# Routed experts of a fused transformer kernel: expert weights made the stationary operand through a fixed buffer, and shares and second biases computed behind the tile loop

## The diff under test

The `w1` product gives its result transposed at once: for each tile ScalarE copies the 512 columns of the tile's `w1` to a fixed double buffer `w1_tile`, and TensorE uses its four 128x128 blocks as stationary operands with the transposed rows moving. ScalarE now reads the expert number too. The copy out of the untransposed product (`activate_slots`), the four transposes (`turn_hidden`) and their buffers are gone; transposed rows and results get separate PSUM banks, the order within a step is new and the pipeline is one step shorter. `turn_shares`, the `cwT` copies, `shared_biases` and the gate copies move from ahead of the loop to behind it, on TensorE between `chunk_scores(0)` and `chunk_scores(1)`.

```diff
-    UP, HT, XY = 2, 4, 6
+    UP, XT, Y = 2, 4, 6
-    STEPS = range(-2, SLOT_TILES + 1)
+    STEPS = range(-2, SLOT_TILES)
     # sync, ahead of the load of yg
-        e.wait_ge(z["shares_taken"], 2 * NB + 1)
+        e.wait_ge(z["shares_taken"], 2 * NB)
     # scalar
-        def activate_slots(j):
+        def take_w1(j, v):
+            if j >= 2:
+                e.wait_ge(z["expert_up_done"], j - 1)
+            e.activation(m["w1_tile"][:, j % 2], m["w1"][:, bass.ds(v, F0)], ACT.Copy).then_inc(z["w1_ready"], 1)
+
+        def take_hidden(j):
             e.wait_ge(z["expert_up_done"], j + 1)
-            if j >= 2:
-                e.wait_ge(z["ht_done"], j - 1)
-            e.activation(m["hr"][:, j % 2], m["bank"][:, UP + j % 2, :], ACT.Copy).then_inc(z["hr_ready"], 1)
-
-        def take_hidden(j):
-            e.wait_ge(z["ht_done"], j + 1)
...
-        for s in seqs:
-            e.wait_ge(z["routing_in_psum"], 2 + s + 1)
-            e.activation(m["cwT"]...).then_inc(z["shares_taken"], 1)
...
+        e.wait_ge(z["bias_taken"], 1)
+        e.wait_ge(z["shared_done"], GROUPS)
+        e.wait_ge(z["experts_loaded"], 32)
+        experts = {0: expert(0)}
+        for j in STEPS:
+            if j + 2 < SLOT_TILES:
+                take_w1(j + 2, experts.pop(j + 2))
+                take_slots(j + 2)
+            if 0 <= j + 1 < SLOT_TILES:
+                take_hidden(j + 1)
+            if j + 3 < SLOT_TILES:
+                experts[j + 3] = expert(j + 3)
+            if j >= 0:
+                take_y(j)
+        for s in seqs:
+            e.wait_ge(z["routing_in_psum"], 3 + s + 1)
+            e.activation(m["cwT"]...).then_inc(z["shares_taken"], 1)
         for s in seqs:
             e.wait_ge(z["shared_done"], GROUPS + (s + 1) * GROUPS // NB)
             e.activation(m["gate"]...).then_inc(z["shares_taken"], 1)
-        e.wait_ge(z["shares_taken"], NB + 1)
-        for j in STEPS:
-            if 0 <= j + 1 < SLOT_TILES:
-                activate_slots(j + 1)
-            if j + 2 < SLOT_TILES:
-                take_slots(j + 2)
-            if j >= 1:
-                take_y(j - 1)
-            if 0 <= j < SLOT_TILES:
-                take_hidden(j)
     # tensor
-        def expert_up(j, v):
+        def expert_up(j):
             e.wait_ge(z["xt_ready"], j + 1)
-            if j >= 2:
-                e.wait_ge(z["hr_ready"], j - 1)
-            out = m["bank"][:, UP + j % 2, :]
-            e.matmul(out, m["xt"][:, j % 2], m["w1"][:, bass.ds(v, F0)], start=True, stop=True).then_inc(z["expert_up_done"], 1)
-
-        def turn_hidden(j):
-            e.wait_ge(z["hr_ready"], j + 1)
+            e.wait_ge(z["w1_ready"], j + 1)
             if j >= 2:
                 e.wait_ge(z["ht_ready"], j - 1)
             for f in range(NF):
-                ins = e.transpose(m["bank"][:, HT + j % 2, ...], m["hr"][:, j % 2, ...], m["ident"][:])
-            ins.then_inc(z["ht_done"], 1)
+                ins = e.matmul(m["bank"][:, UP + j % 2, f * P:(f + 1) * P], m["w1_tile"][:, j % 2, f * P:(f + 1) * P], m["xt"][:, j % 2],
+                               start=True, stop=True)
+            ins.then_inc(z["expert_up_done"], 1)
...
         shared(2)
-        e.wait_ge(z["routing_ready"], SHARES)
+        shared(3)
         e.wait_ge(z["b_loaded"], 32)
-        for s in seqs:
-            turn_shares(s)
-        shared(3)
         e.wait_ge(z["routing_ready"], OWNERS)
...
-        e.wait_ge(z["shares_taken"], NB)
-        for g in range(GROUPS):
-            shared_biases(g)
...
         for j in STEPS:
-            if 0 <= j + 1 < SLOT_TILES:
-                expert_up(j + 1, experts[j + 1])
-                if j + 2 < SLOT_TILES:
-                    experts[j + 2] = expert(j + 2)
-            if j >= 1:
-                expert_down(j - 1, experts.pop(j - 1))
             if j + 2 < SLOT_TILES:
                 turn_slots(j + 2)
-            if 0 <= j < SLOT_TILES:
-                turn_hidden(j)
+            if 0 <= j + 1 < SLOT_TILES:
+                expert_up(j + 1)
+            if j >= 0:
+                v = experts.pop(j)
+                if j + 1 < SLOT_TILES:
+                    experts[j + 1] = expert(j + 1)
+                expert_down(j, v)
...
         chunk_scores(e, m, 0)
-        e.wait_ge(z["shares_taken"], 2 * NB + 1)
+        e.wait_ge(z["routing_ready"], SHARES)
+        for s in seqs:
+            turn_shares(s)
+        e.wait_ge(z["shares_taken"], NB)
+        for g in range(GROUPS):
+            shared_biases(g)
+        e.wait_ge(z["shares_taken"], 2 * NB)
         e.wait_ge(z["kbd_ready"], 2)
         chunk_scores(e, m, 1)
```

More of the change, by code:

```diff
@@ L232 @@
     "shared_scaled", "knorm_ready", "spread_v", "scan_in_psum", "scan_ready", "rows_scaled", "scan_even", "scan_odd", "hidden_done",
-    "act_ready", "shared_done", "xt_done", "xt_ready", "expert_up_done", "hr_ready", "ht_done", "ht_ready", "y_done", "y_ready",
-    "kbd_ready", "tails_zeroed", "steps_done", "steps_in_psum", "steps_ready", "shares_taken", "experts_loaded", "ones_ready",
+    "act_ready", "shared_done", "xt_done", "xt_ready", "expert_up_done", "w1_ready", "ht_ready", "y_done", "y_ready",
+    "kbd_ready", "tails_zeroed", "steps_done", "steps_in_psum", "steps_ready", "shares_taken", "bias_taken", "experts_loaded", "ones_ready",
     "normed", "routing_ready", "routing_in_psum", "keys_ready")
@@ L537, in take_slots, with expert @@
                 e.wait_ge(z["expert_up_done"], j - 1)
-            e.activation(m["xt"][:, j % 2], m["bank"][:, XY + (j - 2) % 2, 0:P], ACT.Copy).then_inc(z["xt_ready"], 1)
-        def activate_slots(j):
-            e.wait_ge(z["expert_up_done"], j + 1)
-            if j >= 2:
-                e.wait_ge(z["ht_done"], j - 1)
-            e.activation(m["hr"][:, j % 2], m["bank"][:, UP + j % 2, :], ACT.Copy).then_inc(z["hr_ready"], 1)
-        def take_hidden(j):
-            e.wait_ge(z["ht_done"], j + 1)
+            e.activation(m["xt"][:, j % 2], m["bank"][:, XT + j % 2, 0:P], ACT.Copy).then_inc(z["xt_ready"], 1)
+        def expert(j):
+            return e.value_load(m["expert_at"][0:1, j:j + 1], min_val=0, max_val=(E - 1) * F0)
+        def take_w1(j, v):
[3 more added lines that the diff above has]
+        def take_hidden(j):
+            e.wait_ge(z["expert_up_done"], j + 1)
             if j >= 2:
@@ L550, in take_hidden @@
             for f in range(NF):
-                ins = e.activation(m["ht"][:, j % 2, f * P:(f + 1) * P], m["bank"][:, HT + j % 2, f * P:(f + 1) * P], ACT.Silu,
+                ins = e.activation(m["ht"][:, j % 2, f * P:(f + 1) * P], m["bank"][:, UP + j % 2, f * P:(f + 1) * P], ACT.Silu,
                                    bias=m["bias_at"][:, f, j:j + 1])
@@ L557, in take_y @@
             e.wait_ge(z["y_done"], j + 1)
-            e.activation(m["xs"][:, j, 0:D], m["bank"][:, XY + (j + 1) % 2, P:2 * P], ACT.Copy, scale=m["xs"][:, j, XCW:XCW + 1]
+            e.activation(m["xs"][:, j, 0:D], m["bank"][:, Y + j % 2, 0:P], ACT.Copy, scale=m["xs"][:, j, XCW:XCW + 1]
                          ).then_inc(z["y_ready"], 1)
@@ L587, in _ @@
             activate(g)
-        for s in seqs:
-            e.wait_ge(z["routing_in_psum"], 2 + s + 1)
-            e.activation(m["cwT"][:, s * T:(s + 1) * T], m["bank"][0:E, HT + s, :], ACT.Copy).then_inc(z["shares_taken"], 1)
-        e.wait_ge(z["routing_in_psum"], 5)
-        e.activation(m["bias_at"].rearrange("p f j -> p (f j)"), m["bank"][:, UP + 1, 0:NF * SLOT_TILES], ACT.Copy).then_inc(z["shares_taken"], 1)
+        e.wait_ge(z["routing_in_psum"], 3)
+        e.activation(m["bias_at"].rearrange("p f j -> p (f j)"), m["bank"][:, UP + 1, 0:NF * SLOT_TILES], ACT.Copy).then_inc(z["bias_taken"], 1)
         e.wait_ge(z["hidden_done"], GROUPS)
@@ L600, in _ @@
             ins.then_inc(z["kbd_ready"], 1)
+        e.wait_ge(z["bias_taken"], 1)
[14 more added lines that the diff above has]
+            e.wait_ge(z["routing_in_psum"], 3 + s + 1)
+            e.activation(m["cwT"][:, s * T:(s + 1) * T], m["bank"][0:E, XT + s, :], ACT.Copy).then_inc(z["shares_taken"], 1)
         for s in seqs:
@@ L684, in turn_shares @@
                     t = s * NT + n
-                    ins = e.matmul(m["bank"][0:E, HT + s, n * P:(n + 1) * P], m["pick"][:, k, t * E:(t + 1) * E], m["ident"][:],
+                    ins = e.matmul(m["bank"][0:E, XT + s, n * P:(n + 1) * P], m["pick"][:, k, t * E:(t + 1) * E], m["ident"][:],
                                    start=(k == 0), stop=(k == TOPK - 1))
@@ L703, in turn_slots @@
                 e.wait_ge(z["xt_ready"], j - 1)
-            e.transpose(m["bank"][:, XY + (j - 2) % 2, 0:P], m["xs"][:, j, 0:D], m["ident"][:]).then_inc(z["xt_done"], 1)
-        def expert_up(j, v):
+            e.transpose(m["bank"][:, XT + j % 2, 0:P], m["xs"][:, j, 0:D], m["ident"][:]).then_inc(z["xt_done"], 1)
+        def expert_up(j):
             e.wait_ge(z["xt_ready"], j + 1)
-            if j >= 2:
```

(15 more changed lines are left out.)

## The program it belongs to

```python
xn = layernorm(x)
s = L0_attn(xn)                      # chunked attention with a recurrent memory, 16 heads of 8
# L0_ffn(xn): 8 experts, F = 512, TOP_K = 2
probs = softmax(xn @ Wg)
vals, idx = top_k(probs, 2)
weights = vals / (sum(vals) + EPS)
cw = zeros((T, E)).at[arange(T)[:, None], idx].set(weights)        # the shares
hpre = einsum('th,ehf->tef', xn, W1) + b1
y = einsum('tef,efh->teh', silu(hpre), W2) + b2
out = einsum('te,teh->th', cw, y)                                   # so cw @ b2 is a dense term
shared = silu(xn @ Ws1 + bs1) @ Ws2 + bs2
x = x + s * silu(out + 0.1 * shared)
...                                                                  # second layer: attention, depth-2 local-attention model
```

## Baseline

| what | value |
|---|---|
| median of 3 runs | 590.95 us (589.0 to 591.42) |
| profiled execution, its own time | 592.1 us |
| its span, slowest core (core 1) | 590.3 us |
| spans of all cores | 572.4 to 590.3 us |
| busy: TensorE / VectorE / ScalarE / GpSimd | 87% / 73% / 57% / 40% |
| `turn_shares` on TensorE (L685) | about 50.0 to 58.5 us |
| `shared(3)` (L668), then first biases (L792) | 58.50 to 61.55 us |
| `shared_biases` (L675, L676) | 61.40 to 66.45 us |
| block-diagonal keys on ScalarE (L599), then the gate copies (L604) | 61.73 to 67.46 us |
| first transpose of a tile (L704), first `w1` product (L711) | 66.38 us, 67.75 us |
| 23rd tile's result taken by ScalarE (L558) | 141.74 to 142.11 us |
| `chunk_scores(0)`, `(1)`, `chunk_steps` (L177, L181, L159) | 142.25 to 149.06 us |
| VectorE's chain on the steps (L1202, L1204), then L147 | 151.05 to 163.30 us |
| granted TensorE clock, 50 to 80 us / 80 to 140 us | 0.65, 0.69, 0.80 / 1.00 |

### Its profile

How to read it: one execution, slowest core, us unless ns; L and a number is a source line. 1 busy time by engine, 2 the same in 40 slices (tenths; PEclk the granted TensorE clock), 3 DMA queues, 4 the chain that set the end, 5 groups by cost and what they waited for, 6 DMA issues and landing times.

```text
span 590.3 us, 11880 instructions; the slowest of 8 cores (572.4 to 590.3 us)
## 1 busy us (share of the span) xinstructions
PE 515.8 (87%) x4473; PEld 377.7 (64%) x4473; DVE 432.8 (73%) x827; ACT 335.5 (57%) x819; POOL 238.3 (40%) x164
## 2 busy tenths in 40 slices
PE   8986899997897648899999989898899999988892
PEld 7874665553664536566777666787675767665692
DVE  3699999941968829978888866456978888867332
ACT  2642577774434516357787666545567678756512
POOL 4074034435737265445555411145535555501111
PEclk9896699998968957789999999999989999999997
DMA  7853920001620000000000002000100000000001
GB/s 164 214 201 68 234 107 19 29 23 45 183 105 10 2 0 9 20 19 20 20 20 20 19 1 81 2 1 10 32 7 19 20 19 20 20 2 2 1 1 36
DMA packets 19818, 26.93 MB, mean 46 GB/s; under 512 B 3985, under 2 KB 14618, under 8 KB 19474
## 3 DMA queue, kind: packets, MB, share of 16 engines
q1 hardware_dynamic: 18514, 23.59, 15.4%
q0 software_dynamic: 1248, 2.57, 1.3%
HBM read 18.02 MB, written 4.63 MB: 38 GB/s over the span
## 4 chain that ended last, share of the span: by engine, by line
PE 38%; DVE 10%; ACT 8%; issue 5%; POOL 3%; ACTq 0%; DVEq 0%; POOLq 0%
PE bank L1424 6%; PE bank L1240 5%; ACT early L1623 4%; PE bank L865 4%; PE bank L1913 3%; PE bank L1410 2%; PE bank L1427 2%; PE bank L1923 2%; PE bank L1530 2%; DVE nmax L1772 2%; PE bank L1507 2%; PE bank L1488 2%; PE bank L1258 2%; PE bank L1462 2%; PE bank L857 2%
## 5 line engine op out<-in xcount | busy, mean ns | idle before, releaser
L1623 ACT ACTIVATE early<-bank,nmax 128x512 f32<-128x512 f32 (+3 forms) x128 | 66.1, 525 | 81.0 <-PE bank L1240 43.8
L890 POOL TENSOR_TENSOR work<-work,sint 128x512 f32<-128x512 f32 x28 | 37.2, 1347 | 90.2 <-ACT work L875 88.0
L1772 DVE TENSOR_REDUCE nmax<-bank 128x2 f32<-128x1024 f32 (+1 forms) x64 | 51.2, 821 | 25.0 <-PE bank L1427 24.5
L126 POOL TENSOR_TENSOR nrm<-nrm,minus_half 128x16 f32<-128x16 f32 x16 | 58.8, 3675 | 4.8 <-DVE nrm L899 3.5
L646 POOL DMA_INDIRECT y_rows<-xs x23 | 26.4, 1149 | 64.6 <-ACT xs L558 64.6
L1723 POOL TENSOR_TENSOR early<-v,rsum 128x512 f32<-128x512 f32 x16 | 27.2, 1700 | 54.0 <-DVE rsum L1779 54.0
L1240 PE MATMUL bank<-early 128*64 128x512 f32 (+3 forms) x256 | 41.5, 445 | 0.2 <-DVE kL L119 0.2
L727 PEld LDWEIGHTS bank<-w,turned 128*128 128x128 f32 x184 | 22.3, 191 | 23.5 <-issue 23.5
L1424 PE MATMUL bank<-qH,kH 64*128 64x512 f32 (+3 forms) x128 | 27.3, 423 | 10.5 <-ACT early L1623 8.1
L727 PE MATMUL bank<-w,turned 128*128 x184 | 26.0, 284 | 6.3 <-ACT turned L551 6.1
L711 PE MATMUL bank<-w,xt 128*128 x46 | 27.8, 687 | 1.9 <-ACT xt L538 1.6
(11 more groups left out here) (312 smaller groups left out, 1533.7 us busy)
## 6 DMA issues: line engine op xcount, KB each, us to landing
w<-in_w SPq DMA_DIRECT2D x2, 2048.0 KB
v2s<-v SPq DMA_DIRECT2D x30, 130.0 KB, 2.3
x_slots<-in_slots SPq DMA_DIRECT2D x1, 1495.0 KB, 14.0
xs<-x_slots SPq DMA_DIRECT2D x2, 520.0 KB, 8.9
early<-late SPq DMA_DIRECT2D x8, 128.0 KB, 4.7
yg<-y_rows SPq DMA_DIRECT2D x4, 256.0 KB, 5.3
wqkv_raw<-in_wqkv SPq DMA_DIRECT2D x1, 768.0 KB, 5.2
turned<-in_wqkv SPq DMA_DIRECT2D x1, 768.0 KB, 4.5
```

Source lines behind the costliest of these rows:

```text
L126: return e.tensor_tensor(a, a, exponent, ALU.pow)
L890: return e.tensor_tensor(o[:, :, :, a:a + half], r[:, :, :, half - a:2 * half - a], m["sint"][:, l, :, t % NT, a:a + half].unsqueeze(2).br ...
L1623: ins = e.activation(m["p1"][:, h, KOFF[k]:KOFF[k] + KLEN[k]], m["bank"][:, FS + h, AT[k]:AT[k] + KLEN[k]], ACT.Exp, bias=m["nmax"][:, p % ...
L1772: ins = e.tensor_reduce(m["nmax"][:, p % 2, k, :], m["bank"][:, FS:FS + 2, AT[k]:AT[k] + KLEN[k]], AX.X, ALU.max, negate=True)
```

## Expected

The prediction took the tile loop, a ring of waits, to bound the time where the change acts. Loop -11, earlier start -2.5 and moved work +8.5 sum to -5 us: 586 us, range 579 to 593.

## On the chip

New time over old: 0.9684, so faster.

The changed kernel is faster: ratio 0.9684 to the kernel before, 95% interval 0.9625 to 0.9742. Beside a median of 591.18 us before, that is about 18.7 us less, or 572.5 us; two executions took 571.0 and 572.55 us.

What follows compares the result with a forecast made beforehand.

Steps and rivals of the forecast that it cites:

- The loop sets the time where the change acts, and up to about 20 us can be gained until VectorE's scan does: Tile loop: VectorE, its scan finished, idles 20.35 us until the first scores, so an earlier loop end counts up to about 20.
- It is a ring, and the new order opens it: Tile loop: no engine is full at 2.98 us a tile; transpose and `w1` product ahead of the `w2` product end the circular wait.
- What remains is work, 2.38 us on ScalarE and 2.4 us on TensorE, 2.5 us a tile, 11 us in all: Tile loop: engine work priced from row times sets the new pace, gaining 23 x 0.48 = 11 us.
- little for waits and for the expert read: Tile loop: unsized allowance for waits and ScalarE's expert read, included in the estimated 2.5 us a tile.
- The first `w1` product comes 2.5 us sooner: Ahead of the loop: TensorE loses transposes (4.45 us and more) and 5 us of biases, but ScalarE's keys (4.8 us) stand first.
- The moved work returns 8.5 us on the path: Behind the loop, before the second scores: transposes 3.5, a copy 0.7, biases 3.6, gate copy 0.7, together 8.5 us.

## Afterwards

### Why the prediction had the direction right and the time wrong

The main cause of the gain is the new tile loop: with it alone, and all other work in its old place, the kernel took 574.0 us, against 572.5 with the whole change and 591.18 before. In the kernel before, the four activations waited behind the copy of the next rows, that copy waited for a transpose, the transpose stood behind the `w2` product, and this waited for the activations of the tile before: a ring of 2.98 us for each tile, in which neither ScalarE nor TensorE was full. The new order lets a tile's activations run a step ahead of its `w2` product. A tile takes 1.97 us, and the loop 48 us in place of 74 us. When only ScalarE's order was put back to the old ring, with the new operand form and the smaller work kept, a tile took 3.01 us and the kernel 595 to 602 us, so without the new order nothing is gained. The order is not shown to be enough by itself: TensorE's work in the old operand form is about 2.4 us a tile (an estimate from the starts of its rows: 0.96 us of `w2` product, five transposes at 0.11 us, about 0.9 us of long product), and no run has the new order with the old form. It takes both to reach 1.97 us.

- "The loop sets the time where the change acts, and up to about 20 us can be gained until VectorE's scan does": right. The scan ends at 120 to 126 us, the memory's steps came forward from 149.06 to 129.94 us on the slowest core, 19.1 us, and on four of the eight cores TensorE now waits for the scan.
- "It is a ring, and the new order opens it": right, shown by the order put back, with 3.01 us a tile.
- "What remains is work, 2.38 us on ScalarE and 2.4 us on TensorE, 2.5 us a tile, 11 us in all": this step failed. The durations of rows were added, and they overlap. In the same rows of the kernel before the copy of the rows starts 0.17 us ahead of the next instruction and not 0.28, the scaled result 0.27 and not 0.36; eight passes of the `w2` product (1.13 us) give way to the transpose after 0.96 us. By starts the work of a tile after the change is 0.25 + 0.52 + 0.19 + 1.01 = 1.97 us on ScalarE, and TensorE's three groups start 0.97, 0.11 and 0.89 us apart, the same 1.97. The "little for waits and for the expert read" did not show either: in the steady loop neither ScalarE nor TensorE waits (core 4). The loop gave 26.5 us (74.4 to 47.9) in place of 11. On core 4, where it gave 27.4, it was 22.7 us from the first result to the last and 4.7 us from the first `w1` product to the first result (9.5 to 4.8), which the prediction had not counted.
- The Trainium skill, "ScalarE: Activation LUTs", section "What ACT_TABLE_LOAD costs", gives 186 ns + 0.833 ns an element for an activation, 93 ns more with a pointer operand, and an overlap of about 93 ns from one to the next. An estimate by it is 5 x 293 + 200 + 519 ns = 2.18 us a tile. The trace agrees for the 512-column copy, 0.52 us against 519 ns, and not for the activations, of which the page's figures make 293 ns from one to the next: they start 0.25 to 0.27 us apart, in the full loop and in the kernel before alike (there the row of 1.14 us is three such distances and the 0.38 us of the last one). The measured 1.97 us decides.
- "The first `w1` product comes 2.5 us sooner": right in sign and too large. Against the end of the scan of the same core it came 1.2 us sooner with the move alone and 1.6 us with the whole change, on the late cores; on the others the loop starts when the first rows have been loaded, for which TensorE waits 8.0 to 9.8 us in the changed kernel.
- "The moved work returns 8.5 us on the path": a little low as a price, and right as a place on the late cores only. It takes about 10 us (last result to steps 13.4 us in place of 3.2 us), but on the other four cores the wait for the scan covers it. With the move alone the kernel took 600.4 us, some 8 us more than before; with the new loop alone it took 574.0 us, as good as the whole change with its 572.5. So the move gives nothing that can be measured. With the scan cut short by 6 of its 32 steps it costs: the memory's steps start at 127.4 us on a late core with the moved work behind the loop and at 117.8 us with it ahead. The times point the same way, 571 against 564 us, but the second is a single execution.

With the loop's measured 26.5 us in the sum, -26.5 - 2.5 + 8.5 is -20.5 us, or 570.5 us: the mis-sized loop term is the whole of the miss, and it drove the range as well. That the sum then comes so near holds for the late cores, whose path it describes. On the others VectorE's scan sets the end, and it does so near the same time by luck: with the loop's term alone the sum would give 564.5 us, and the kernel with the new loop alone took 574.0, held by the scan.

Left open: why the loop starts later on the cores of one die, by some 10 us before the change. In the kernel before ScalarE has a wait of 7 to 10 us on each of these cores, between 36 and 54 us, that the trace puts down to no engine of the core, and TensorE has gaps at the same time. One die's cores start the loop later in every trace, on die 0 or on die 1, and no run was made for it. Open too is how much of a tile's 1.01 us the order would give without the new operand form.

### What to carry to other kernels

Price an engine's share of a loop by the distance between the starts of its rows in a stretch where it didn't wait; durations of neighbouring rows overlap and add up to too much (here 2.38 us against 1.97). When the engines of a loop all wait a little in each turn, follow the waits round until they come back to the first instruction: if the ring closes within one turn, its latency is the pace, and removing work outside the ring gains nothing until a consumer is moved a step later (3.01 us a tile with the ring closed, 1.97 with it open, at the same work). Before work is moved behind a stage, look what else ends there: a wait for another engine hides it, and it shows again when that engine becomes faster.

### What the runs showed of the hardware

Once ScalarE is never idle, its recorded durations grow without its pace falling: the 128x128 copy out of PSUM shows 0.37 us in the last tiles and in the kernel before, and 0.86 us in the full loop, where its neighbours start 0.25 us later.

TensorE's granted clock fell behind the loop. Three stretches of core 4 after:

```profile
114.00:116.40 2.40, 2.40 (x24) 2.38 (x22) 2.40 (x8) 0.60 (x1) 0.00 (x0) 1.00 0.00 0
116.40:120.20 3.80, 3.11 (x12) 0.44 (x10) 3.77 (x12) 2.08 (x3) 0.00 (x0) 0.50 0.34 100
126.00:130.00 4.00, 3.98 (x57) 3.78 (x58) 3.80 (x4) 0.00 (x0) 3.95 (x4) 0.50 0.02 6
```

It fell at 116.4 us, while TensorE was still at the moved second biases and before its wait for the scan began at 120.2 us, and it stayed at 0.50 of full speed, the lower of the two levels (1.2 GHz), until the memory's steps were done. They take 3.92 us; before the change they took 2.15 us. So on this core 1.8 us of the gain go back to the clock, and on the four cores that wait for the scan the steps take 3.6 to 3.9 us. The wait alone can go with the same fall: with the new loop alone, core 1 has no moved work behind the loop, the clock fell at 123.2 us in its 4.80 us of waiting for the scan, and its steps take 3.92 us too, while core 3, which waits 1.94 us, takes 2.13 us.
